# A four-layer graph network on one core: gathers by edge tile instead of by visit in the two plain passes

**Profiler page.** One profiled execution on the slowest core, in us unless ns is written; L12 is line 12 of the kernel. 1 busy time (PEld: TensorE's weight loads), 2 busy tenths in 40 slices (PEclk: granted clock), 3 DMA queues, 4 the chain that ended last, 5 costly groups with the idle time before them and its releaser, 6 DMA issues. The chain is left out here.

```text
span 9115.4 us, 87174 instructions
## 1 busy us (share of the span) xinstructions
PE 3893.0 (43%) x18625; PEld 3702.5 (41%) x18626; DVE 1257.5 (14%) x2483; ACT 3397.5 (37%) x9227; POOL 6445.2 (71%) x6784
## 2 busy tenths in 40 slices
PE   6433333333522342423436666565660433424335
PEld 6333333333422332423436555555660423424324
DVE  7100000000330100101120000000022112112113
ACT  1334343443423342433443443434330433424325
POOL 1677777777577777777747777777767777777774
PEclk7555555555555555555555555555555555555555
DMA  2211111111221111111112222222213111111111
GB/s 59 77 26 26 26 26 26 26 26 26 87 50 27 27 27 26 27 27 27 27 35 56 54 54 53 53 56 55 56 35 73 31 30 31 31 31 31 31 31 24
DMA packets 313449, 352.90 MB, mean 39 GB/s; under 512 B 155648, under 2 KB 188518, under 8 KB 309836
## 3 DMA queue, kind: packets, MB, share of 16 engines
q0 software_dynamic: 217552, 231.94, 14.8%
q1 hardware_dynamic: 95664, 117.96, 4.0%
HBM read 309.69 MB, written 42.24 MB: 39 GB/s over the span
## 5 line engine op out<-in xcount | busy, mean ns | idle before, releaser
L820 POOL DMA_INDIRECT rows_l<-table,idx_c_l x3320 | 3132.5, 944 | 1296.7 <-issue 1011.2
L1048 POOL DMA_INDIRECT rows_a<-table,idx_c_a x3200 | 3054.7, 955 | 1048.2 <-issue 1048.2
L576 PE MATMUL acc_l<-rows_l,hot_l 128*128 128x65 f32 x6640 | 1492.0, 415 | 1892.3 <-DMA rows_l<-table,idx_c_l 1881.8
L576 PEld LDWEIGHTS acc_l<-rows_l,hot_l 128*128 128x128 f32 x6640 | 1464.3, 333 | 1927.5 <-issue 1927.5
L576 PE MATMUL acc_a<-msg_a,hot_a 128*128 128x66 f32 (+1 forms) x6640 | 1463.5, 423 | 385.2 <-DVE msg_a L1157 252.6
L576 PEld LDWEIGHTS acc_a<-msg_a,hot_a 128*128 128x128 f32 x6640 | 1429.9, 332 | 423.5 <-issue 423.5
L722 ACT ACTIVATE dist_a<-iota,neg_c_a 128x128 bf16<-128x128 f32 x3320 | 1049.7, 386 | 310.2 <-PE acc_a L576 310.2
L722 ACT ACTIVATE dist_l<-iota,neg_c_l 128x128 bf16<-128x128 f32 x3320 | 1049.6, 386 | 35.5 <-PE acc_l L576 27.5
L773 ACT COPY idx_c_l<-src_tl 128x16 int32 (+1 forms) x208 | 42.3, 203 | 2411.0 <-PE acc_l L576 2386.3
L1218 PE MATMUL work_a<-ident,rows_a 128*128 128x128 f32 (+3 forms) x75 | 23.8, 441 | 2015.8 <-DMA rows_a<-table,idx_c_a 2015.8
L998 ACT ACTIVATE score_a<-score_a 128x128 f32<-128x128 f32 (+1 forms) x30 | 14.1, 469 | 2226.9 <-DVE score_a L1126 2226.9
(11 more groups left out here) (259 smaller groups left out, 2112.6 us busy)
## 6 DMA issues: line engine op xcount, KB each, us to landing
rows_l<-table,idx_c_l POOLq DMA_INDIRECT x3320, 2.4
rows_a<-table,idx_c_a POOLq DMA_INDIRECT x3320, 2.5
feat<-edge_attr SPq DMA_DIRECT2D x25, 1125.0 KB
feat<-edge_attr SPq DMA_DIRECT2D x25, 937.5 KB
table<-stage SPq DMA_DIRECT2D x49, 260.0 KB
spread<-zero SPq DMA_DIRECT2D x12, 832.0 KB, 13.5
starts_l<-spread SPq DMA_DIRECT2D x2, 3328.0 KB, 11.9
target<-target_d SPq DMA_DIRECT2D x5, 832.0 KB, 7.8
```

The costliest lines, as they stand in the source:

```text
L576: return nc.tensor.matmul(acc[:, bass.ds(at, row.shape[-1])], hot, row, start=False, stop=True, skip_group_check=True)
L820: pool.indirect_dma_start(rows[:, s, k, 0:D], None, table, bass.IndirectOffsetOnAxis(idx_c[:, s, k:k + 1], 0))\
L1048: pool.indirect_dma_start(rows[:, u, k, 0:row], None, table, bass.IndirectOffsetOnAxis(idx_c[:, u, k:k + 1], 0)).then_inc(gathered[u], 16)
```

**Starting point.**

- time, median of 3: 9118.71 us (9114.09 to 9118.87)
- profiled execution: its own time, its span: 9117.19 us, 9115.4 us
- granted clock of TensorE, mean: 0.507 of full speed
- busy: GpSimd / TensorE / ScalarE / VectorE: 71% / 43% / 37% / 14% of the span
- setup: 0 to 272.5 us
- gathers of layer 0's pass: 272.5 to about 2347 us, 1,660 of them
- gathers of layer 2's pass: 4683 to about 6758 us, 1,660 of them

**Reference program.**

```python
# layers 0 and 2, the "plain" ones: an unweighted sum over the incoming edges, then a small MLP
agg = segment_sum(x[edge_src] * norm, edge_dst)          # layer 0, norm from the degrees
h = gelu(agg @ w1 + b1) @ w2 + b2
neigh = segment_sum(feat[src], dst)                      # layer 2
h = relu(((1 + eps) * feat + neigh) @ W1 + b1) @ W2 + b2
# layers 1 and 3: a softmax over the incoming edges weights the sum
alpha = ex / segment_sum(ex, dst)[dst]
h_out = segment_sum(alpha[:, None] * z_s, dst)
# layer 3 also reads a feature row per edge (206,250 x 64)
w_e = einsum('ehd,hd->eh', inputs_edge @ W_edge, attn_edge)
```

**Patch.** The plain passes gather each tile once, 1,612 gathers a pass instead of 1,660, into a ring of 96 places indexed by the tile's number. A visit reads the rows of its tile from the ring at an offset, `(tile mod 96) * 65`, from a second row of the table `offs`; the matmul then has two offsets from registers, one for its output and one for its moving operand. Both rows are loaded into TensorE's registers for 16 visits at a time. TensorE still waits by chunk: before the visits of chunk c it waits for the gathers of tile chunk c. In the last 64 visits the waits stand at visits 1600, 1604 and 1608, for four tiles each; the tile behind visit v has a number up to 48 below v. The setup also makes a table of sources by tile (three loads, a cast, 13 transposes and a copy) and the places (six small VectorE operations). To make room, some buffers of the setup and of the other passes now lie in parts of larger ones.

```diff
-                rows = tsb(f"rows_{tag}", [P, SLOTS, CH, D + 1])
+                rows = tsb(f"rows_{tag}", [P, PLACES, D + 1])
...
+                        def tiles(i, s, n):
+
+                            if not (isinstance(i, int) and i == 0):
+                                act.wait_ge(summed, 1 + i * (PLACES // QUAD) + ((s + 1) * CH - PLACES + NB - 1) // QUAD)
+                            if not (isinstance(i, int) and i == 0 and s < 2):
+                                act.wait_ge(gathered[s % 2], 16 * CH * (i * (ROUND // 2) + s // 2))
+                            nc.scalar.copy(idx_c[:, s, 0:n], src_tt[:, bass.ds(i * PLACES + s * CH, n)]).then_inc(chunk_ready, 1)
...
+                        def body(i):
+                            for s in range(ROUND):
+                                tiles(i, s, CH)
+                                marks(i, s + 1)
+                                hots(i, s, CH)
...
-                                    pool.indirect_dma_start(rows[:, s, k, 0:D], None, table, bass.IndirectOffsetOnAxis(idx_c[:, s, k:k + 1], 0))\
-                                        .then_inc(gathered_last[k // QUAD * QUAD] if last else gathered[s], 16)
-
-                        steps(pool, body)
+                                last = tiles < PLACES and (s + 1) * CH > tiles
+                                for k in range(REST_T if last else CH):
+                                    pool.indirect_dma_start(rows[:, s * CH + k, 0:D], None, table, bass.IndirectOffsetOnAxis(idx_c[:, s, k:k + 1], 0))\
+                                        .then_inc(gathered_last[k // QUAD * QUAD] if last else gathered[s % 2], 16)
+
+                        body(0, PLACES)
+                        with pool.Fori(1, FULLS) as i:
+                            body(i, PLACES)
+                        body(FULLS, T - FULLS * PLACES)
...
-                                if not last:
-                                    pe.wait_ge(gathered[s], 16 * CH * (i + 1))
-                                for k in range(end if last else CH):
+                                ends = end < CH
+                                c = (i * SLOTS + s) * CH
+                                _, at = nc.values_load_multi_w_load_instructions(offs[0:1, bass.ds(c, CH)], engines=PE_ONLY, min_val=0, max_val=TOP)
+                                _, place = nc.values_load_multi_w_load_instructions(offs[1:2, bass.ds(c, CH)], engines=PE_ONLY, min_val=0,
+                                                                                    max_val=(PLACES - 1) * (D + 1))
+                                if not ends:
+                                    pe.wait_ge(gathered[s % 2], 16 * CH * (i * (SLOTS // 2) + s // 2 + 1))
+                                for k in range(end if s == SLOTS - 1 else CH):
                                     n = s * CH + k
-                                    if last and k % QUAD == 0:
-                                        pe.wait_ge(gathered_last[k], 16 * QUAD)
+                                    if ends and n in gathered_last:
+                                        pe.wait_ge(gathered_last[n], 16 * QUAD)
...
-                                    ins = add_visit(acc, at[k], hot[:, n % DEPTH], rows[:, s, k, :])
+                                    ins = add_visit(acc, at[k], hot[:, n % DEPTH], places[:, bass.ds(place[k], D + 1)])
```

More of the change, by code:

```diff
@@ L49 @@
 RING = 16
+PLACES = 96
+ROUND = PLACES // CH
+FULLS = T // PLACES
+CHUNKS = -(-T // CH)
+REST_T = T - (CHUNKS - 1) * CH
+VCHUNKS = -(-VU // CH)
+REST_V = VU - (VCHUNKS - 1) * CH
 DEPTH = 32
@@ L75 @@
 assert E == EQ * PIECES * UNITS * UNIT * 2 and V == BODY * ITERS and VU % QUAD == 0 and V - VU < QUAD * 2 and T == HCH * HSLOTS * HITERS and NB == BPB * NG
+assert REST_T % QUAD == 0 and REST_V % QUAD == 0 and ROUND % 2 == 0 and DEPTH == 2 * CH and (PLACES - CH - (NB - 1)) % CH == 0 and CHUNKS == (ITERS - 1) * SLOTS + 1
 class Count:
@@ L174, in build @@
         neg_tl = sb("neg_tl", [P, V])
-        offs = sb("offs", [1, V], I32)
+        src_tt = sb("src_tt", [P, T], I32)
+        offs = sb("offs", [2, V], I32)
         mneg_f = sb("mneg_f", [P, G, P], BF16)
@@ L195, in build @@
         edges_d = dram("edges_d", (T, 3 * P), I32)
-        offs_d = dram("offs_d", (V,), I32)
+        offs_d = dram("offs_d", (2 * V,), I32)
         key_d = dram("key_d", (VP + 2,))
@@ L230, in build @@
             after = tsb("after", [P, G, P])
-            prev_s = tsb("prev_s", [P, V])
+            prev_s = dst_r[:].bitcast(F32).rearrange("p g c -> p (g c)")
             base_f = tsb("base_f", [P, G])
@@ L241, in build @@
             part_i = edges_r[:].rearrange("p g x -> p (g x)")[:, V:V + T]
+            src_r = edges_r[:].rearrange("p g x -> p (g x)")[:, V + T:V + T + V].rearrange("p (g c) -> p g c", c=P)
             lo16 = tsb("lo16", [P, T], BF16)
@@ L254, in build @@
             off_f = tsb("off_f", [P, G])
-            off_i = tsb("off_i", [P, G], I32)
+            off_i = tsb("off_i", [P, 2, G], I32)
             ends = tsb("ends", [1, 2])
@@ L268, in build @@
             tiles_in = sem("tiles_in")
+            tiles_cast = sem("tiles_cast")
+            tiles_turned = sem("tiles_turned")
+            tiles_kept = sem("tiles_kept")
             edges_out = sem("edges_out")
@@ L315, in _ @@
                     nc.gpsimd.memset(dst_r[:], N).then_inc(blank, 1)
+                    nc.gpsimd.memset(src_r[:, G - 1:G], N).then_inc(blank, 1)
                     nc.gpsimd.memset(xcur[:], 0.0).then_inc(blank, 1)
@@ L329, in _ @@
                                             base=0, pattern=[[1, P]], channel_multiplier=-1).then_inc(consts, 1)
+                    pool.wait_ge(tiles_cast, 1)
                     pool.wait_ge(edges_out, 16 * 9)
@@ L336, in _ @@
                 def _(sp):
-                    sp.wait_ge(blank, 5)
+                    sp.wait_ge(blank, 6)
                     a, b, rest = rows_of(dst)
@@ L343, in _ @@
                     sp.dma_start(src_h[0:E - P * (T - 1), T - 1:T], src[P * (T - 1):E].unsqueeze(1)).then_inc(src_in, 16)
+                    a, b, rest = rows_of(src)
+                    sp.dma_start(src_r[:, 0:a.shape[1], :], a).then_inc(tiles_in, 16)
+                    sp.dma_start(src_r[0:rest, a.shape[1], :], b).then_inc(tiles_in, 16)
+                    sp.dma_start(src_r[rest:rest + 1, a.shape[1], 0:REST], src[E - REST:E].unsqueeze(0)).then_inc(tiles_in, 16)
                     for n, flat in enumerate((src, dst, etype)):
@@ L358, in _ @@
                     sp.dma_start(key_s[:], key_d[1:VP + 1].rearrange("(p j) -> p j", p=P)).then_inc(keys_in, 16)
-                    sp.dma_start(prev_s[:], key_d[0:VP].rearrange("(p j) -> p j", p=P)).then_inc(keys_in, 16)
+                    sp.dma_start(prev_s, key_d[0:VP].rearrange("(p j) -> p j", p=P)).then_inc(keys_in, 16)
                     sp.dma_start(et_d.rearrange("(g q c) -> q g c", q=P, c=P), et_f[:]).then_inc(et_out, 16)
                     sp.wait_ge(off_ready, 1)
-                    sp.dma_start(offs_d.rearrange("(g q) -> q g", q=P), off_i[:], allow_slow_non_contiguous=True).then_inc(off_out, 16)
+                    sp.dma_start(offs_d.rearrange("(n g q) -> q n g", n=2, q=P), off_i[:], allow_slow_non_contiguous=True).then_inc(off_out, 16)
                     sp.wait_ge(off_out, 16)
-                    sp.dma_start(offs[:], offs_d.unsqueeze(0)).then_inc(off_in, 16)
+                    sp.dma_start(offs[:], offs_d.rearrange("(n v) -> n v", n=2)).then_inc(off_in, 16)
                     sp.wait_ge(off_in, 16)
@@ L433, in _ @@
                         link(nc.vector.tensor_tensor(off_f[:], off_f[:], q[:], ALU.add))
-                    nc.vector.tensor_copy(off_i[:], off_f[:]).then_inc(off_ready, 1)
+                    link(nc.vector.tensor_copy(off_i[:, 0], off_f[:]))
+                    link(nc.vector.tensor_scalar(q[:], tile_f[:], float(-(-(1 << 16) // PLACES)), None, ALU.mult))
+                    link(nc.vector.tensor_copy(base_i[:], q[:]))
+                    link(nc.vector.tensor_scalar(base_i[:], base_i[:], 16, None, ALU.arith_shift_right))
+                    link(nc.vector.tensor_copy(q[:], base_i[:]))
+                    link(nc.vector.scalar_tensor_tensor(q[:], q[:], float(-PLACES), tile_f[:], ALU.mult, ALU.add))
+                    nc.vector.tensor_scalar(off_i[:, 1], q[:], float(D + 1), None, ALU.mult).then_inc(off_ready, 1)
                     count(1)
@@ L450, in _ @@
                     dve.wait_ge(keys_in, 64)
-                    link(nc.vector.tensor_tensor(inside[:], key_s[:], prev_s[:], ALU.is_equal))
+                    link(nc.vector.tensor_tensor(inside[:], key_s[:], prev_s, ALU.is_equal))
                     link(nc.vector.tensor_scalar(first_dst[:], key_s[:, 0:1], 0.0, None, ALU.max))
@@ L483, in _ @@
                     nc.scalar.copy(iota_v[:], iota_vi).then_inc(visits_ready, 1)
+                    act.wait_ge(tiles_in, 48)
```

(94 more changed lines are left out.)

**After the run.** Slower: a run takes 0.77% more time than it did.

The changed kernel took 9186.49 us (median of 8 runs, 9181.38 to 9191.49) against 9117.75 us before: a ratio of 1.0077, 95% interval 1.0066 to 1.0088. That is 69 us slower, where 36 us faster was forecast. The profiled execution took 9186.51 us, with a span of 9184.8 us and a mean granted clock of 0.508 of full speed (0.507 before).

A forecast was written before the change was run, and what follows sets the result against it. The prediction took GpSimd's gathers to bound both plain passes. Gains of 26 us in layer 0's pass and 15 us in layer 2's, less 5 us of setup, gave 36 us: 9083 us, range 9050 to 9120.

The forecast's parts named there:

- GpSimd bound both passes: Both plain passes: a gather starts every 1.25 us, 0.94 busy and 0.30 of issue, while TensorE waits for gathers.
- dropping 48 gathers at 1.25 us: GpSimd in each plain pass: the last gather comes 60 us sooner, 120 us in both passes.
- 48 more visits: TensorE behind the last gather: 52 visits remain where 4 did; at 0.443 us each the added ones cost 21 us a pass.
- eight units of edge scores: Tail of layer 2's pass: eight units fall behind the last gather at 1.7 us each, 14 us in all.
- a load of 16 offsets costs 2.2 us: TensorE at chunk starts: a load stops it about 2.2 us where nothing hides it; three tail starts, two tables, about 13 us.
- The tail of layer 0's pass: Behind layer 0's last gather: visits and loads give back 34 of the 60 us, so the pass gains 26 us.
- TensorE keeps up within layer 2's pass: Per 64 visits, visits 28.4, units 19 and loads 18 us take 65 of the gathers' 80 us, leaving about 0.23 us a visit.
- the feared way to a slower kernel: Moving operand's offset costs TensorE's sequencer over 0.23 us a visit; at 0.3, about 9230 us. Slower by over 0.2%: chance 0.11.
- the setup would cost 5 us: Setup before the passes: its additions mostly run beside VectorE's counting and cost 5 us.

**Why the prediction was wrong.**

**The main cause.** The change made the kernel 69 us slower mainly because each chunk of 16 visits (a visit is one tile's matmul into one block of nodes) now needs a second load of 16 offsets into TensorE's registers, and every loaded value passes through a range check that takes the sequencer 0.28 us: 4.5 us a chunk beside the 1.1 us of the load. With only the check of the second table left out, the changed kernel took 9130.4 us instead of 9186.5, 56 us less. With the load left out as well and a constant operand it took 9127.0 us; with the constant operand but both checked loads 9183.5 us. The second cause is a pause of GpSimd that came with two shared gather semaphores: the old kernel with them (and the later refill of indices that they need) took 9167.8 us against 9118.8, 49 us more, and with the later refill alone 9118.1. Together they are as large as the 105 us between forecast and result.

**That GpSimd bound both passes, and that dropping 48 gathers at 1.25 us would end each 60 us sooner: right before the change, wrong after.** The rate of a gather did not change (0.94 us busy, 0.30 us of issue). But GpSimd pauses for 1.7 us after every 112 gathers, 14 times a pass, so the gathers of layer 0's pass shrank from 2071.0 to 2035.2 us, 36 us instead of 60, and those of layer 2's by 29 us. The diff shows the change from one semaphore per slot to `s % 2`, and the forecast had no term for it. The trace of the kernel before had a warning: in the attention passes, whose gathers use two semaphores, GpSimd sat idle for over 3 us once in every full group of 128 gathers.

**That 48 more visits and eight units of edge scores (groups of transposes and small matmuls for layer 3) fall behind the last gather: right for the visits, two short for the units.** The changed kernel with the second table's load left out had 33.4 us behind the last gather of layer 0's pass and 51.9 us behind that of layer 2's. The forecast's terms with one stop of 2.2 us at each of three chunk starts, added to the 5.2 and 7.7 us of before, come to 33 and 46 us (5.2 + 21 + 6.6; 7.7 + 21 + 14 + 6.6 - 3). In layer 2's pass ten units, not eight, were still to come when the last gather started, 3.4 us of the 6 us difference.

**That a load of 16 offsets costs 2.2 us and a second one 2.2 us more: this is the step that failed.** 2.2 us was read from the idle time in front of a chunk of matmuls. It was the part of the load that showed. Before the change, near the end of layer 0's pass:

```profile
2331.13 7.09 PE L576 MATMUL acc_l<-rows_l,hot_l 128*128 128x65 f32 x32 [11.95 <-DMA rows_l<-table,idx_c_l]
2340.12 3.67 PE L576 MATMUL acc_l<-rows_l,hot_l 128*128 128x65 f32 x16 [1.90 <-issue]
```

The sequencer works ahead of the array: between these lines one load began at 2334.19 us and its last check ended at 2339.86 us, 5.7 us, while the matmuls already queued ran on until about 2338.2, and only 1.90 us of idle time was left. The second load finds nothing more to hide behind, so it adds its full 5.7 us: after the change the stops are 7.6 to 8.9 us, where the forecast had 4.4. (The Trainium skill, Advanced Engine Details and Errata, section Engine Queue Depths, gives TensorE's queue a depth of 64 on this chip, and those of ScalarE, VectorE and GpSimd 8. The 4 us by which the sequencer ran ahead here agree with a deep queue; no run here varied it.) The tail of layer 0's pass was forecast to grow by 34 us and grew by 47: 10 us in three stops of 7.6 us instead of 4.4, and 3.5 us in eight visits that the checks in front of visit 1600 kept behind the last gather.

**That TensorE keeps up within layer 2's pass, 65 of 80 us per 64 visits: wrong by the same term.** The visits and units were sized well (48.3 us of the 81.9 measured), but the four chunk starts take 33.6 us (8.94 + 8.05 + 8.51 + 8.12) and not 18. TensorE set the pace and reached the last gather late: 96.8 us stood behind it instead of 7.7, with five chunk starts (39.9 us) where the forecast had three of 4.4 us. Of these 89 us more, the changed kernel without the second table's check takes back 40 us (56.6 left).

**That an offset in the moving operand might cost TensorE time at each visit, the feared way to a slower kernel: it did not.** 16 visits took 7.08 us after and 7.09 before, and with a constant operand and both loads kept the kernel took 9183.5 us, the changed kernel's time within its spread. The feared outcome, TensorE setting layer 2's pace, did come, by another way.

**That the setup would cost 5 us: too much.** The first gather of layer 0's pass started at 271.7 us instead of 272.5, and all that lies outside the two passes took 2 us less.

The sum closes. Forecast -36, measured +69, 105 us apart: in layer 0's pass 24 us of pauses and 13 us behind the last gather; in layer 2's 31 us of gathers (at the pauses there 2.9 to 6.7 us pass from start to start, against 1.25 us; why a few are longer than 3 us is not shown) and 44 us behind them; less 7 us in setup and the rest. Without the check 9130.4 us remain, 12 us above before; the pauses cost 49 us in the old kernel. A kernel with neither was not run; by subtraction it would stand near 9081 us, an estimate from these two runs that takes the pauses to cost the same there.

**What to carry to other kernels.**

The idle time that a register load leaves in front of the next matmul is what is left after the sequencer's lead is spent, not its price: read the load's own records, and price a second load in full. Where values come from a table into registers, count the range checks, 16 of them here cost four times the load, and see whether the engine has that time left per chunk. When a ring is regrouped, keep its semaphores one for each slot, or measure the issuing engine anew: in layer 0's pass a saving of 48 gathers lost 24 us of 60 to a change of bookkeeping that the diff hardly shows.

**What was unexpected in the hardware.**

- Range checks of loaded register values take 0.28 us each on TensorE's sequencer, 4.5 us for 16, against 1.10 us for the load of all 16. The Trainium skill, DMA: Bandwidth & Descriptors, section Latency and other measured facts, names a floor of about 600 ns for a `tensor_load`; the 1.10 us measured here, for 16 registers, lies above it.
- With two semaphores for chunks of 16 gathers GpSimd pauses once in every 112 gathers, first behind the 113th, in a loop or in straight code; with four such pauses don't occur. Why is open. The attention passes of layers 1 and 3, which use two semaphores for groups of 128 gathers, show a pause behind the 113th gather of each full group before the change as well, as in this line of GpSimd's timeline before:

```profile
2803.22 0.94 POOL L1048 DMA_INDIRECT rows_a<-table,idx_c_a  x1 [3.39 <-issue]
```

  3.39 us where 0.30 is the rule; whether more semaphores would remove these was not tried.
